# A fused self-attention and grouped-projection kernel: earlier eviction slots, two buffers for one exponential tile

### What does this kernel compute?

```python
# x: (4, 512, 64, 64), N = 64*64 = 4096, CI = 128
xf = x.reshape(b, c, n)
q = einsum('oc,bcn->bon', wq, xf) + bq[:, None]
k = einsum('oc,bcn->bon', wk, xf) + bk[:, None]
v = einsum('oc,bcn->bon', wv, xf) + bv[:, None]
attn = softmax(einsum('bci,bcj->bij', q, k), axis=-1)     # 4096 x 4096 for each image
out = einsum('bcj,bij->bci', v, attn)
x = (einsum('oc,bcn->bon', wo, out) + bo[:, None]).reshape(b, c, h, w) + x
# layer 1: four groups of 128 channels, each with a 128 x 128 matrix wc
xr = transpose(x, (0, 2, 3, 1)).reshape(B, H, W, 4, 128)
out = einsum('bhwij,ijk->bhwik', xr, wc)
return gelu(x + out, approximate=False)
```

### What was edited?

The slots of ScalarE's high parts of V, K and Q go from 6, 10, 14 to 5, 9, 13. VectorE's low parts stay in slots 6, 10 and 14, but stand there behind the running maximum and ahead of the slot's own low parts and sums, where they stood behind these. `odd_nat` gets two buffers, so that ScalarE's next tile waits for the sum before the last one and not for the last one. The tile `a_sb` is dropped, and the normalised product is written over `rsum_all`. The spills on the DMA queue move with the slots, so that K's spill stands ahead of the loads of slot 10.

```diff
         even_lo = sb("even_lo", [P, 2, QC], fp32r)
         odd_hi = sb("odd_hi", [P, QC], fp32r)
         odd_lo = sb("odd_lo", [P, QC], fp32r)
-        odd_nat = sb("odd_nat", [P, QC])
+        odd_nat = sb("odd_nat", [P, 2, QC])
 
         max_sb = sb("max_sb", [P, 2, QC])
         max_col = sb("max_col", [P, PT])
...
         warm = sb("warm", [P, 1])
         rsum_col = sb("rsum_col", [P, PT])
         rsum_all = sb("rsum_all", [P, QC])
-        a_sb = sb("a_sb", [P, QC])
         a_hi = sb("a_hi", [P, QC], fp32r)
         a_lo = sb("a_lo", [P, QC], fp32r)
 
...
         SETUP_STEPS = 3 + CT + 1
         LOADS2 = 2 + CT
         V_AT = 2
-        V_OUT_AT = 6
+        V_OUT_AT = 5
         K_AT = {7: (0,), 8: (1, 2), 9: (3,)}
-        K_OUT_AT = 10
+        K_OUT_AT = 9
         Q_AT = {11: (0,), 12: (1, 2), 13: (3,)}
-        Q_OUT_AT = 14
+        Q_OUT_AT = 13
         Y_LOAD_AT = 10
         A_AT = 3
         XS_AT = 5
...
                                        start=(i == 0), stop=False)
                 if p % 2:
                     pe.wait_ge(expn_done, CHUNKS * g + p // 2 + 1)
-                    mm = pe.matmul(pv_ps[:, :], v_nat[:, p // 2, :], odd_nat[:, :], start=False,
+                    mm = pe.matmul(pv_ps[:, :], v_nat[:, p // 2, :], odd_nat[:, p // 2 % 2, :], start=False,
                                    stop=(p == LAST))
                 mm.then_inc(pv_done, 1)
 
...
                         act.wait_ge(q_lo_done, CHUNKS)
                     act.activation(p_ps[:, i % 2, :], s_sb[:, p, h, :], ACT.Exp).then_inc(exps_done, 1)
                 if p % 2:
-                    if not first or p > 1:
-                        act.wait_ge(natsum_done, CHUNKS * g + p // 2)
-                    act.activation(odd_nat[:, :], s_sb[:, p, 1, :], ACT.Exp).then_inc(expn_done, 1)
+                    if not first or p > 3:
+                        act.wait_ge(natsum_done, CHUNKS * g + p // 2 - 1)
+                    act.activation(odd_nat[:, p // 2 % 2, :], s_sb[:, p, 1, :], ACT.Exp).then_inc(expn_done, 1)
 
             def layer2(c, m, to, of):
                 act.wait_ge(y_ready, CT * m + c + 1)
...
 
             def split_a(g):
                 act.wait_ge(a_done, g + 1)
-                act.activation(a_hi[:, :], a_sb[:, :], ACT.Copy).then_inc(a_hi_done, 1)
+                act.activation(a_hi[:, :], rsum_all[:, :], ACT.Copy).then_inc(a_hi_done, 1)
 
             def period(g, first=False, ahead=True, project=True):
                 n = g + CHUNKS
...
 
             def split_a(g):
                 pool.wait_ge(a_hi_done, g + 1)
-                pool.tensor_tensor(a_lo[:, :], a_sb[:, :], a_hi[:, :].bitcast(fp32),
+                pool.tensor_tensor(a_lo[:, :], rsum_all[:, :], a_hi[:, :].bitcast(fp32),
                                    ALU.subtract).then_inc(a_lo_done, 1)
 
             def native_sum(p, g):
                 k = p // 2
                 pool.wait_ge(expn_done, CHUNKS * g + k + 1)
                 if k == 0:
-                    pool.tensor_tensor(nat_sum[:, :], odd_nat[:, :], ones[:, :].broadcast_to([P, QC]), ALU.mult)\
+                    pool.tensor_tensor(nat_sum[:, :], odd_nat[:, k % 2, :], ones[:, :].broadcast_to([P, QC]), ALU.mult)\
                         .then_inc(natsum_done, 1)
                 else:
                     pool.wait_ge(natsum_done, CHUNKS * g + k)
-                    pool.tensor_tensor(nat_sum[:, :], odd_nat[:, :], nat_sum[:, :], ALU.add)\
+                    pool.tensor_tensor(nat_sum[:, :], odd_nat[:, k % 2, :], nat_sum[:, :], ALU.add)\
                         .then_inc(natsum_done, 1)
 
             def period(g, first=False, project=True):
...
                 dve.wait_ge(pv_done, PAIRS * (g + 1))
                 if not first:
                     dve.wait_ge(a_lo_done, g)
-                dve.tensor_tensor(a_sb[:, :], pv_ps[:, :], rsum_all[:, :], ALU.mult).then_inc(a_done, 1)
+                dve.tensor_tensor(rsum_all[:, :], pv_ps[:, :], rsum_all[:, :], ALU.mult).then_inc(a_done, 1)
 
             def period(g, first=False, ahead=True, project=True):
                 n = g + CHUNKS
                 for p in range(PAIRS):
                     if p and ahead:
                         running_max(p - 1, g + 1)
+                    if project and p - 1 == V_OUT_AT:
+                        new_values(n, w_ps, stage_hi[:, 0:SPLIT * P], stage_lo[:, 0:SPLIT * P])
+                    if project and p - 1 == K_OUT_AT:
+                        keys(n, stage_hi[:, :], stage_lo[:, :])
+                    if project and p - 1 == Q_OUT_AT:
+                        queries(n, w_ps[:, :], stage_hi[:, :], stage_lo[:, :])
                     for i, h in tiles(p):
                         rest_of_split(p, i, h, g)
                         running_sum(i, g)
-                    if project and p == V_OUT_AT:
-                        new_values(n, w_ps, stage_hi[:, 0:SPLIT * P], stage_lo[:, 0:SPLIT * P])
-                    if project and p == K_OUT_AT:
-                        keys(n, stage_hi[:, :], stage_lo[:, :])
-                    if project and p == Q_OUT_AT:
-                        queries(n, w_ps[:, :], stage_hi[:, :], stage_lo[:, :])
                 if ahead:
                     running_max(LAST, g + 1)
                     fold_max(g + 1)
```

### What does the profiler show before the change?

One profiled execution on the slowest core, in us unless ns is written; L12 is line 12 of the kernel. 1 busy time (PEld: TensorE's weight loads), 2 busy tenths in 40 slices (PEclk: granted clock), 3 DMA queues, 4 the chain that ended last, 5 costly groups with the idle time before them and its releaser, 6 DMA issues.

```text
span 2269.0 us, 32364 instructions
## 1 busy us (share of the span) xinstructions
PE 2134.5 (94%) x9260; PEld 1584.2 (70%) x9260; DVE 1718.1 (76%) x2354; ACT 1801.4 (79%) x2653; POOL 1726.8 (76%) x967
## 2 busy tenths in 40 slices
PE   7988999999999999999998999999999999999987
PEld 6867767777667777677776777776777666666653
DVE  3377778777778777778777787777787888888874
ACT  3477878878878878788877788788888888888885
POOL 3377777977778877779876688777788788888885
PEclk9998999999999999999999999999999999999999
DMA  4111221222442221211434212212233311111110
GB/s 172 56 55 57 73 91 46 81 82 92 137 131 72 83 82 65 92 67 60 135 109 135 90 48 82 82 65 91 77 116 120 102 47 47 46 46 46 46 56 37
DMA packets 109827, 182.41 MB, mean 80 GB/s; under 512 B 12624, under 2 KB 32080, under 8 KB 109776
## 3 DMA queue, kind: packets, MB, share of 16 engines
q1 hardware_dynamic: 109776, 181.72, 23.9%
HBM read 108.27 MB, written 73.40 MB: 80 GB/s over the span
## 4 chain that ended last, share of the span: by engine, by line
PE 46%; POOL 30%; issue 12%; ACT 7%; DVE 4%; ACTq 0%; POOLq 0%; DMA 0%; DVEq 0%; SPq 0%
POOL s_sb L768 19%; PE s_ps L380 5%; PE s_ps L381 5%; PE s_ps L382 5%; PE pv_ps L418 4%; POOL nat_sum L756 3%; POOL s_sb L765 3%; PE w_ps L382 3%; PE w_ps L380 3%; PE pv_ps L380 3%; PE w_ps L381 3%; PE pv_ps L381 3%; PE pv_ps L382 3%; PE p_ps L423 2%; PE w_ps L423 2%
## 5 line engine op out<-in xcount | busy, mean ns | idle before, releaser
L768 POOL TENSOR_TENSOR s_sb<-s_sb,max_all 128x1024 f32<-128x1024 f32 x480 | 1149.7, 2417 | 0.0
L848 DVE TENSOR_TENSOR max_sb<-s_ps,max_sb 128x1024 f32<-128x1024 f32 x480 | 585.0, 1219 | 133.4 <-ACT s_sb L600 128.0
L600 ACT ACTIVATE s_sb<-s_ps 128x1024 f32<-128x1024 f32 x512 | 525.7, 1027 | 196.1 <-PE s_ps L382 151.7
L380 PE MATMUL s_ps<-q_hi,k_lo 128*128 128x512 f32 x1024 | 473.2, 462 | 21.5 <-DVE max_sb L845 8.0
L871 DVE TENSOR_TENSOR sum_sb<-p_ps,sum_sb 128x512 f32<-128x512 f32 x704 | 479.5, 681 | 0.0
L626 ACT ACTIVATE p_ps<-s_sb 128x512 f32<-128x512 f32 x768 | 436.2, 592 | 1.8 <-DVE sum_sb L871 1.6
L756 POOL TENSOR_TENSOR nat_sum<-odd_nat,nat_sum 128x512 f32<-128x512 f32 x224 | 294.2, 1313 | 164.8 <-ACT odd_nat L630 164.8
L863 DVE TENSOR_TENSOR even_lo<-p_ps,even_hi 128x512 fp32r<-128x512 f32 x512 | 350.9, 685 | 88.8 <-ACT p_ps L626 87.0
L381 PE MATMUL s_ps<-q_lo,k_hi 128*128 128x512 f32 x1024 | 405.1, 396 | 0.0
L382 PE MATMUL s_ps<-q_hi,k_hi 128*128 128x512 f32 x1024 | 404.9, 395 | 0.0
L765 POOL TENSOR_TENSOR s_sb<-s_sb,max_all 128x512 f32<-128x512 f32 x64 | 80.7, 1282 | 286.2 <-ACT max_all L638 286.2
(11 more groups left out here) (124 smaller groups left out, 3216.4 us busy)
## 6 DMA issues: line engine op xcount, KB each, us to landing
x_raw<-in_x_dram SPq DMA_DIRECT2D x220, 256.0 KB, 3.7
out_dram<-x_raw SPq DMA_DIRECT2D x124, 256.0 KB, 3.5
s_sb<-in_x_dram SPq DMA_DIRECT2D x9, 1024.0 KB, 8.0
q_hi_scratch<-stage_hi SPq DMA_DIRECT2D x31, 256.0 KB, 2.0
q_lo_scratch<-stage_lo SPq DMA_DIRECT2D x31, 256.0 KB, 2.3
q_hi<-q_hi_scratch SPq DMA_DIRECT2D x31, 256.0 KB, 3.2
q_lo<-q_lo_scratch SPq DMA_DIRECT2D x31, 256.0 KB, 3.5
k_hi_scratch<-stage_hi SPq DMA_DIRECT2D x24, 256.0 KB, 2.0
```

The lines of the kernel that those rows point to most:

```text
L380: pe.matmul(o, a_lo, b_hi, start=start, stop=False)
L600: act.activation(s_sb[:, p, :, :], s_ps[:, p % 2, :, :], ACT.Copy).then_inc(s_saved, 1)
L768: pool.tensor_tensor(s_sb[:, p, :, :], s_sb[:, p, :, :], max_all[:, None, :].broadcast_to([P, 2, QC]), ALU.subtract)\
L848: dve.tensor_tensor(max_sb[:, :, :], s_ps[:, p % 2, :, :], max_sb[:, :, :], ALU.max)\
```

### How fast was the old version?

| | |
|---|---|
| median of 3 runs | 2270.62 us (2270.24 to 2271.16) |
| profiled execution's own time | 2270.83 us |
| span in the profile | 2269.0 us |
| mean granted clock | 0.989 |
| busy, TensorE matmul | 2134.5 us (94%) |
| busy, ScalarE | 1801.4 us (79%) |
| busy, GpSimd | 1726.8 us (76%) |
| busy, VectorE | 1718.1 us (76%) |
| chain that ended last | TensorE 46%, GpSimd 30%, issue 12%, ScalarE 7%, VectorE 4% |

### What was expected?

The prediction took TensorE to set the pace, busy 64.25 of 67.40 us in a projecting period. 37 us from Q's wait and 1 us from the second buffer gave 2270.6 - 38, about 2233 us, range 2215 to 2250.

### What happened to the run time?

Run time went down by 3.8%.

The changed kernel takes 2184.12 us (median of 4 runs, 2181.79 to 2185.96) against 2270.55 us: a ratio of 0.9618, interval 0.9602 to 0.9635. In the profiles the spans are 2184.2 and 2269.0 us.

What follows compares the result with a forecast made beforehand.

Steps and rivals of the forecast that it cites:

- Q's wait goes, and its gain is cut by the running sums: At layer2(0) in slot 15, the 2.25 us wait for Q's low part goes; about 1.6 us a period won, 37 us.
- The second buffer is off TensorE's path: Most of ScalarE's 78.5 us of waiting for GpSimd's sum goes, off TensorE's path; earlier evictions counted at 1 us.
- About 3.15 us a period can be won at most: In one projecting period of 67.40 us TensorE is busy 64.25 us, so about 3.15 us is the most winnable.
- V's and K's evictions ahead of the exponentials delay the value products: Slots 6 and 10: value products wait 1.5 us for each, 24 periods lose 72 us, time near 2306 us.

### Why was the prediction wrong: the second buffer was on TensorE's path?

The measured gain of 86 us (2270.55 to 2184.12) comes from two waits of TensorE, about equal in size, and the forecast saw one. A period is the work on one chunk of 512 queries, in 16 slots, one for each pair of 128-key tiles. In 24 of the 32 periods TensorE also projects V, K and Q of a later chunk, and 23 of these have a wait for Q's low part (the value minus its rounded high part); the 7 later ones counted here project nothing. By the length of periods in which the granted clock stayed up: with Q's eviction alone moved, a projecting period fell from 68.57 to 66.86 us, 1.71 us in each of 23, 39 us. With the second buffer alone it fell to 67.24 us, 1.33 us in each of 23, and each of 7 later periods from 59.19 to 58.07 us: 31 + 8 = 39 us. Put in where Q's eviction was already moved, the second buffer took the kernel from 2223.46 to 2186.29 us, 37 us. (The product over `rsum_all` came with it; that edit alone left the time at 2274.28 us, a ratio of 1.0002.) V's and K's moves add 0.1 us a period, 2 us. The remaining 5 us of the profiles' 85 are mostly three periods of the kernel before that a lower clock had lengthened by 1.5 us each.

**Q's wait goes, and its gain is cut by the running sums: right.** The forecast was 1.6 us of the 2.25, with a new wait of 0.65 us for the last sum. Measured were 1.71 us with Q's eviction alone moved (2223.46 us), and a new wait of 0.76 us. That the new wait comes from VectorE's order was shown too: with the running maximum of the last pair but one put behind the last sum it went, and the changed kernel with that edit took 2160.39 us.

**"The second buffer is off TensorE's path", 1 us: this step failed; 37 to 39 us were measured.** It was argued from TensorE's busy share and from the wait standing on ScalarE. But an engine's wait reaches another through whatever it releases late. ScalarE's wait in the timeline of the kernel before, and then the chain of work that ended last, which shows the whole way (start us, us, what):

```profile
1042.83 0.63 ACT L630 ACTIVATE odd_nat<-s_sb 128x512 f32<-128x512 f32 x1 [1.56 <-POOL nat_sum L756]
```

```profile
1041.48 1.32 POOL nat_sum L756
1042.80 0.02 issue
1042.83 0.64 ACT odd_nat L630
...
1044.49 1.05 ACT even_hi L615
1045.54 0.51 ACT xs_hi L583
1046.06 1.02 ACT p_ps L626 x2
...
1048.10 0.62 ACT odd_hi L617
1048.72 0.38 ACT stage_hi L595
...
1049.37 0.07 DVE stage_lo L839
...
1049.85 1.22 DVE max_sb L848
...
1051.11 0.50 PE s_ps L380
```

GpSimd's sum held ScalarE's `odd_nat` for 1.56 us; ScalarE's high part of V came later by that, then V's low part and the running maximum on VectorE, and both released TensorE: K's projection started 0.8 us late and the scores of slot 8 1.3 us late, set against the kernel after. (In a later period the scores start 0.5 us late in slot 5 and some 0.1 us more at every second slot after it, behind the running maximum.) The second buffer ends that chain at its second link. GpSimd had 30% of the chain that ended last, and that share is what was passed over; after the change it is 2%.

**The wait in slot 7, where K's projection begins, bears the wrong name in the trace.** It is put down to GpSimd's low part of x. With the second buffer alone K's projection started at 907.82 us, while that low part ended only at 908.62. The wait is for V's low part, which ended 0.08 us sooner than the named one. A reader who trusts the label sees a GpSimd limit that the change doesn't touch.

**"About 3.15 us a period can be won at most": a bound that isn't one.** It took TensorE's idle time for all that can be won, and read it from a window that was not a whole period (67.40 of 68.57 us). The idle time of the whole period is also 3.15 us, but of the 3.14 us won only 2.14 were idle; the busy time itself fell from 65.42 to 64.42 us, since matmuls overlap (they last 0.40 us and start 0.23 us apart here) and a stall undoes that. K's first started 0.96 us behind the matmul before it, of which only 0.56 us are recorded as idle, and it is itself recorded longer, 0.50 us for 0.40 us. The changed kernel with two of the running maxima moved as well took 2149.3 us, with projecting periods of 64.1 us, 4.4 us below the kernel before.

**V's and K's evictions ahead of the exponentials delay the value products: did not happen in the changed kernel.** With V's eviction put back to its slot of before the time was the same (2185.03 us), with V's and K's put back 2186.29 us. It did begin to show with the three evictions moved and only one buffer (2213.75 us), where TensorE's wait for the even low part grew from 10.2 to 15.6 us; with the second buffer it is 10.9 us.

**What the forecast had no term for: the lower clock behind a wait.** With Q's eviction alone put back the changed kernel took 2245.11 us, 61 us more, of which the period lengths without the clock explain 40. In 13 of the 20 projecting periods that don't stand at the start or at an image's first chunk, the granted clock fell to about half for some 3.4 us, within 1 us of the end of the 2.25 us wait, and the period grew by 1.6 us: 21 us. With the second buffer alone that happened in 14 of 20, which is why that kernel took 2249.49 us and showed only 22 us of its 39. So the gains of the two parts don't add in time, though they do in the length of periods with the clock up. Q's wait is as long in the kernel before, where the clock fell in 3 of the 20; why it falls more often with the second buffer in isn't shown.

### What carries over to other kernels?

Before a wait on a side engine is called off the path, follow what that engine releases next, and look at its share of the chain that ended last, not at its busy share. When a wait is named after one of two releasers that end within 0.1 us, find which of them the waiting line really asks for. Removing an engine's wait by reordering another's queue can move the limit to the next item in that queue; look for that item at once (here the last running sum, worth 24 us more), and take out recurring stalls of TensorE of some 2 us first, since they can cost more than their length.

### What did the runs show of the hardware?

The granted clock of TensorE can fall behind a single wait in a period of some 67 us. Where TensorE stood 2.25 us for Q's low part, with the second buffer in, the clock fell from 2.4 to 1.2 GHz for about 3.4 us in 14 of 20 projecting periods (V, K and Q in their slots as before; periods at the start and at an image's first chunk are left out) and in 13 of 20 (Q alone put back). With a wait of 1.95 us (the high part early, the low part late) it fell in 19. With a wait of 0.76 us at the same place (the low part between the two tiles of its slot) it fell in none. The Trainium skill's page "TensorE: Matmul & The Clock Gate", section "HAM oscillation — how this bites in real kernels", describes TensorE falling back to the lower clock again and again when each round of work ends in a wait; the traces agree that it recurs, with 1.6 us lost each time. They differ in the wait: the page's is for a transfer and lasts some 3 to 5 us, and here 1.95 to 2.25 us for VectorE were enough. Why the kernel before, with the same wait, shows only 3 such periods of 20 (5 of 20 with the tile `a_sb` dropped alone) was not tried and stays open.
